# Key projection copied out by ScalarE, block-diagonal key operand built in two halves on VectorE and GpSimd

## The chip, the cores and the metric

The kernel runs on one core of one Trainium2 chip. Its time is device microseconds per execution. The kernel before has a median of 180.1 us over 2 runs (179.99 and 180.2). Everything below is in fp32 unless another type is named.

## The reference

One transformer layer over 8 batches of 256 tokens with 128 features. A small projection of a conditioning vector gives six modulation vectors per batch. Then

```
h = layernorm(x) * (1 + ca) + sa
x = x + ga * attention(h)          # 16 heads of 8, window of 32 keys to either side
h = layernorm(x) * (1 + cb) + sb
x = x + gb * experts(h)            # 8 experts of width 64, best 2 of the best 2 groups
```

In the attention Q, K and V are projections of `h`, the scores `Q K^T / sqrt(8)` are masked to the window, a softmax is taken over the keys, and the weighted values go through an output projection. The experts are gated by sigmoid scores with a bias used for the choice alone.

## The kernel before, in words

The kernel is written engine by engine, with semaphores by hand: each engine has one list of work, and `step(i)` on each engine runs for the batches i = 0 to 7. Three batches are in flight in one step. Step i does the scores and softmax of batch i, the end of the attention of batch i-1 (its second half of weighted values, output projection, residual, second norm, routing), the expert layer of batch i-2, and it prepares the projections of batch i+1 and the first norm of batch i+2. Instructions of one engine run in the order in which its list is written; nothing reorders them. Short names for the engines: PE is TensorE, DVE is VectorE, ACT is ScalarE, POOL is GpSimd.

**Keys.** A head has only 8 features, so four heads share a group of 32 partitions, and the four groups `hg` use four row groups of the PE array. The scores of a block of 32 keys (`kb`) use as weights a 32 x 128 block in which each of the four heads `g` of the group has its keys in columns of its own and zeros elsewhere. This block-diagonal operand is `k_bd` (128 partitions, 8 key blocks x 4 heads x 32 keys, 1024 elements in a partition). `project_qkv(b)` on PE (L571 to L574) writes K, transposed (features on partitions, 256 tokens), into PSUM bank W2, then Q and V into W0. `keep_k(b)` on DVE (L822 to L829) builds `k_bd` with one multiplication (L827): the keys, read from PSUM with a step of 8 elements and repeated for the four heads, times a 0/1 column of the constants (`C_HEAD`) that says to which head a partition belongs. It waits for the K product (`k_ps`) and for the scores of the batch before, which read `k_bd` last.

**Who waits for the keys.** `scores(i, 0)` on PE (L587, 40 matmuls of fp32 for each half of the queries) is the first work of step i; it waits for `k_ready` and for `q_ready`, the copy of Q by ACT (`keep_q`, L420). `transpose_o(i-1)` (L692), which writes bank W2 over the K product, waits for `k_ready` too.

**The lists around it.** At the end of step i:

- PE: `subtract_max(i, 1)` (L602), `down(i-2, 0)` (L679), `project_qkv(i+1)`, `down(i-2, 1)` (L679); then step i+1: `scores(i+1, 0)`, `weigh_values(i, 1)` (L619), `up(i-1, 0)` (L657 to L659), `transpose_o(i)` (L692), `subtract_max(i+1, 0)` (L602).
- DVE: `route_compare(i-1)` (the last instruction is `ebeat`, L875), `keep_k(i+1)` (L827), in step 0 `split_low` (L975), `gate_output(i-2)` (`y_g`, L959, which waits for `down(i-2, 1)`), `route_weights(i-1)` (`rank`, `wsel` L912, up to `cw` L919); then step i+1: `block_max` (L835), `row_maximum` (L846, `shift` L853), `normalise_o(i)` (`rden`, L936, which waits for `transpose_o(i)`).
- ACT: `exponentials(i, 1)` (L467, two of them), in steps 0 and 1 `keep_gates` (L449), `keep_q(i+1)` (L420), `keep_v(i+1)` (L426), `norm1_apply(i+2)` (L399); then step i+1: `keep_o(i)` (`o_t`, L474).
- POOL: `low_part(i-1)` (`h_lo`, L354), `scale_x(i+2)` (four small instructions, L317 to L324, on which `norm1_apply(i+2)` waits), `add_output(i-2)` (`out_sb`, L360, which waits for `y_g`), `scale_wo(i)` (`wo_g`, L335).
- SP issues all loads and stores but one; none of its work reads or writes K.

Before the steps, `keep_k(0)` stands on DVE between the constants and `norm1(1)`, and POOL runs `scale_x(0)` and `scale_x(1)`.

Of the kernel before, what the change touches and what calls it, by code (L numbers as in the profile page):

```python
# [31 lines left out]
KB = 32  # L32
# [5 lines left out]
QT = 2  # L38
# [70 lines left out]
def view(ap, dims):  # L109

    return bass.AP(ap.tensor, ap.offset, [list(ap.ap[0])] + [list(d) for d in dims])


def program(nc, x, wqkv, wo, gate_w, bias, w_gu, w_down, c_t, wmod, consts, v_spill, out):
    with ExitStack() as ctx:
        def sb(name, shape, dt=F32):
            return ctx.enter_context(nc.sbuf_tensor(name, shape, dt))

        def sem(name):
# [28 lines left out]

        q_sb = sb("q_sb", [128, S])

        k_bd = sb("k_bd", [128, NKB, G, KB])
        v_sb = sb("v_sb", [128, G, NT, NHG * DH])
        v_bd = sb("v_bd", [128, VB, NKB, NHG, VW])
# [64 lines left out]
        route_step, cw_ready, gate_a_ready, act_ready, yg_ready = (  # L218
            sem("route_step"), sem("cw_ready"), sem("gate_a_ready"), sem("act_ready"), sem("yg_ready"))

        h_ready, q_ready, k_ready, probs_ready, o_ready, ont_ready = (
            sem("h_ready"), sem("q_ready"), sem("k_ready"), sem("probs_ready"), sem("o_ready"), sem("ont_ready"))
        v_kept, v_spilled, v_ready, h2_hi_ready = sem("v_kept"), sem("v_spilled"), sem("v_ready"), sem("h2_hi_ready")
# [19 lines left out]
                step(i, i + 1 < B, i >= 1, i >= 2)  # L243

        ident = con[:, C_ID:C_ID + 128]

        def up_banks(b, t):

# [63 lines left out]
        @block.gpsimd  # L312
        def _(pool):
            def norm_scale(b, var, mv, veps, negm, step_done, rs, rs_done, used, sh, ready):

                wait(pool, var, b, NT, NT)
                nc.gpsimd.tensor_scalar(veps[:], mv[:, :, 1], EPS, None, ALU.add).then_inc(step_done, 1)  # L317
                wait(pool, ready, b, 1, 0)
                nc.gpsimd.tensor_scalar(negm[:], mv[:, :, 0], -1.0, None, ALU.mult).then_inc(step_done, 1)
                wait(pool, step_done, b, 2, 2)  # L320
                wait(pool, used, b, NT, 0)
                nc.gpsimd.tensor_tensor(rs[:], veps[:], minus_half[:], ALU.pow).then_inc(rs_done, 1)
                wait(pool, rs_done, b, 1, 1)
                nc.gpsimd.tensor_tensor(sh[:], negm[:], rs[:], ALU.mult).then_inc(ready, 1)  # L324

            def scale_x(b):
                norm_scale(b, ln1_var, mv1, veps1, negm1, eps1_step, rstd1, rstd1_step, xn1_ready, shift1, shift1_ready)

            def scale_wo(i):

                if i == 0:
                    pool.wait_ge(w_loaded, 5 * 16)
                pool.wait_ge(gate_row_ready, min(i // 2 + 1, 4))
                wait(pool, wo_ps, i, 1, 0)
                nc.gpsimd.tensor_tensor(wo_g[:], wo_sb[:], gate_row[:, i, 0, :], ALU.mult).then_inc(wog_ready, 1)  # L335

            def weigh_experts(b, t):

                wait(pool, cw_ready, b, 1, 1)
                wait(pool, act_ready, b, NT, t + 1)  # L340
                wait(pool, actt_ps, b, NT, 0)
                nc.gpsimd.tensor_tensor(  # L342
                    act_w[:, t, :].rearrange("p (e i) -> p e i", e=E),
                    act[:, t, :].rearrange("p (e i) -> p e i", e=E),
                    view(cw[:, t, :], [[1, E], [0, I]]), ALU.mult).then_inc(actw_ready, 1)

            def scale_x1(i):
                norm_scale(i, ln2_var, mv2, veps2, negm2, eps2_step, rstd2, rstd2_step, xn2_ready, shift2, shift2_ready)

            def low_part(i):  # L350

                wait(pool, h2_hi_ready, i, 1, 1)
                wait(pool, up_ps, i, NT, 0)
                nc.gpsimd.tensor_tensor(h2_lo[:], h2_t[:], h2_hi[:].bitcast(F32), ALU.subtract)\  # L354
                  .then_inc(h2_lo_ready, 1)

            def add_output(b):
                wait(pool, yg_ready, b, 1, 1)
                wait(pool, out_stored, b, 16, 0)
                nc.gpsimd.tensor_tensor(out_sb[:], y_g[:], x1[:, b % 2], ALU.add).then_inc(out_ready, 1)  # L360

            def step(i, pre, tail, ffn):
                if ffn:
                    weigh_experts(i - 2, 0)
                if tail:
                    scale_x1(i - 1)
                if ffn:
                    weigh_experts(i - 2, 1)
                if tail:
                    low_part(i - 1)  # L370
                if i + 2 < B:
                    scale_x(i + 2)
                if ffn:
                    add_output(i - 2)
                scale_wo(i)

            nc.gpsimd.memset(minus_half[:], -0.5).then_inc(zeroed, 1)
            nc.gpsimd.memset(v_bd[:], 0.0).then_inc(zeroed, 1)
            nc.gpsimd.memset(o_t[:], 0.0).then_inc(zeroed, 1)
            pool.wait_ge(zeroed, 3)  # L380
            scale_x(0)
            scale_x(1)
            steps(step)

            weigh_experts(B - 2, 0)
            scale_x1(B - 1)
            weigh_experts(B - 2, 1)
            low_part(B - 1)
            weigh_experts(B - 1, 0)
            add_output(B - 2)  # L390
# [3 lines left out]
        def _(act_e):  # L394
# [15 lines left out]
            def modulate_x(b):  # L410

                wait(act_e, xt_ps, b, 1, 1)
                wait(act_e, qv_ps, b, 1, 0)
                nc.scalar.activation(view(h_t[:, 0:1], BY_ROW), ps[:, W0, 0:S], ACT.Identity, scale=mod[:, CA, b:b + 1],
                                     bias=mod[:, SA, b:b + 1]).then_inc(h_ready, 1)

            def keep_q(b):
                wait(act_e, qv_ps, b, 1, 1)
# [68 lines left out]
            def step(i, pre, tail, ffn):  # L487
# [28 lines left out]
                if i < 2:  # L516
                    keep_gates(2 * i + 1)
                if pre:
                    keep_q(i + 1)
                    keep_v(i + 1)  # L520
                if i + 2 < B:
# [7 lines left out]
            act_e.wait_ge(mod1_ready, 2)  # L529
            modulate_x(0)  # L530
            act_e.wait_ge(zeroed, 3)
            keep_q(0)
            keep_v(0)
            norm1_apply(1)
# [19 lines left out]
        def _(pe):  # L554
# [22 lines left out]

            def scores(i, t):
                if t == 0:
                    wait(pe, k_ready, i, 1, 1)  # L580
                    wait(pe, q_ready, i, 1, 1)
                wait(pe, probs_ready, i, PARTS, t * NPAIR)
                for n, (kb, lo, hi) in enumerate(key_blocks(t)):
# [99 lines left out]
            def transpose_o(i):  # L683
# [1 line left out]
                wait(pe, o_ready, i, 2, 2)  # L685
                wait(pe, ex_ready, i - 1, 1, 1)
                if i + 1 < B:
                    wait(pe, k_ready, i + 1, 1, 1)
                for t in range(NT):
                    for pair in range(2):  # L690
                        at = (t * 2 + pair) * 128
# [117 lines left out]
        def _(dve):  # L809
# [10 lines left out]
                wait(dve, x_loaded[b % XBUF], b // XBUF, 16, 16)  # L820
                norm_stats(b, x_sb[:, b % XBUF], stats1, ln1_stat, mv1, ln1_var, rstd1_step)

            def keep_k(b):

                wait(dve, k_ps, b, 1, 1)
                wait(dve, scores_ps, b, QT * NHG, 0)
                nc.vector.tensor_tensor(k_bd[:], view(ps[:, W2, 0:1], [[1, NKB], [0, G], [NKB, KB]]),  # L827
                                        view(con[:, C_HEAD:C_HEAD + 1], [[0, NKB], [1, G], [0, KB]]),
                                        ALU.mult).then_inc(k_ready, 1)  # L829

            def block_max(i, t):

# [160 lines left out]
            def step(i, pre, tail, ffn):  # L993
# [17 lines left out]
                if tail:  # L1011
                    route_compare(i - 1)
                if pre:
                    keep_k(i + 1)
                if i == 0:
                    split_low()
                if ffn:
# [1 line left out]
                if tail:  # L1019
# [22 lines left out]
            dve.wait_ge(zeroed, 3)  # L1042
            nc.vector.tensor_copy(view(v_bd[:, 0, 0, 0, G * DH:G * DH + 1], [[VW, VB * NKB * NHG], [1, G]]),
                                  view(con[:, C_DEN:C_DEN + 1], [[0, VB * NKB * NHG], [1, G]])).then_inc(dens_made, 1)
            keep_k(0)
            norm1(1)
            steps(step)

# [51 lines left out]
```

## Time and profile before

| | |
|---|---|
| median of the runs | 180.1 us |
| the profiled execution, its own time | 178.7 us |
| its span, first to last instruction | 176.9 us |
| PE busy | 150.1 us (85%) |
| PE weight loads busy | 128.6 us (73%) |
| DVE busy | 128.0 us (72%) |
| ACT busy | 89.5 us (51%) |
| POOL busy | 54.8 us (31%) |
| chain that ended last | PE 55%, DVE 24%, issue 9%, ACT 8%, POOL 2% |
| mean granted TensorE clock | 0.942 |

A busy share is the time in which an engine executes anything; the chain that ended last is followed back from the last instruction, at each step to what released it. "issue" in it is time in which the engine waited for nothing that the profile shows. Times in the views count from the start of the span; the execution's own time is 1.8 us longer than the span. This execution is 1.4 us shorter than the median of the runs.

### The profile page before, as it was taken

The page shows a single profiled execution, that of the slowest core. Times are in us where ns is not written, and L with a number is a line of the kernel's source. Part 1 is how long each engine was busy: PE and PEld are TensorE (multiplying, and loading weights), DVE is VectorE, ACT ScalarE, POOL GpSimd, SP SyncE. Part 2 cuts the span into 40 slices and gives each one's busy share as a digit, 9 for nine tenths or more (in the row PEclk, how much of TensorE's full clock was granted, in tenths as well). Part 3 has the DMA queues.
Part 4 walks back from the last instruction along what each step waited for, and adds up shares of the span by engine and source line. Part 5 has one row for each costly group of instructions (what it writes and reads, how often), then busy time and mean ns, then how long its engine had stood idle before and what let it go on. Part 6 is the DMA issues. An engine that isn't in the chain of part 4 may idle for free.

```text
span 176.9 us, 5001 instructions
## 1 busy us (share of the span) xinstructions
PE 150.1 (85%) x1948; PEld 128.6 (73%) x1948; DVE 128.0 (72%) x350; ACT 89.5 (51%) x175; POOL 54.8 (31%) x109
## 2 busy tenths in 40 slices
PE   0486895686998999899989998998999899968964
PEld 0364794665786998699869977996899689846753
DVE  2149232856687989899989998999799979771582
ACT  3313146543855684568447653856482837434221
POOL 6230300002402542345143705360532062254030
PEclk9996569999999999999999999999999999985599
DMA  5924300251024103500440142014102420100002
GB/s 149 259 76 41 44 0 0 33 32 33 0 38 27 30 4 41 73 14 9 41 74 4 25 28 39 6 32 31 32 0 33 24 39 0 33 2 0 0 0 59
DMA packets 47430, 6.21 MB, mean 35 GB/s; under 512 B 42416, under 2 KB 47024, under 8 KB 47408
## 3 DMA queue, kind: packets, MB, share of 16 engines
q1 hardware_dynamic: 47264, 5.90, 21.4%
q8 instruction: 15, 0.25, 0.6%
q14 instruction: 7, 0.06, 0.1%
q10 hardware_dynamic: 144, 0.00, 0.0%
HBM read 3.81 MB, written 2.10 MB: 33 GB/s over the span
## 4 chain that ended last, share of the span: by engine, by line
PE 55%; DVE 24%; issue 9%; ACT 8%; POOL 2%; DMA 1%; ACTq 0%; POOLq 0%; DVEq 0%
PE ps L587 8%; PE ps L619 8%; PE ps L679 7%; DVE blkmax L835 6%; PE ps L672 4%; PE ps L558 4%; PE ps L602 3%; PE ps L706 3%; DVE shift L853 2%; PE ps L571 2%; PE ps L657 2%; PE ps L659 2%; PE ps L658 2%; PE ps L630 2%; DVE wsel L912 2%
## 5 line engine op out<-in xcount | busy, mean ns | idle before, releaser
L835 DVE TRANSPOSE_TENSOR_REDUCE blkmax<-ps 128x44 f32<-128x1408 f32 x16 | 26.3, 1643 | 6.1 <-PE ps L594 6.1
L342 POOL TENSOR_TENSOR act_w<-act,cw 128x512 f32<-128x512 f32 x15 | 15.7, 1045 | 47.8 <-issue 33.5
L467 ACT ACTIVATE probs<-ps 128x704 f32<-128x704 f32 x32 | 23.1, 754 | 4.5 <-PE ps L602 3.7
L587 PEld LDWEIGHTS ps<-q_sb,k_bd 32*128 32x128 f32 x640 | 20.4, 195 | 6.6 <-issue 3.1
L619 PE MATMUL ps<-probs,v_bd 128*36 128x64 f32 (+2 forms) x640 | 24.2, 233 | 0.4 <-issue 0.4
L587 PE MATMUL ps<-q_sb,k_bd 32*128 32x96 f32 (+2 forms) x640 | 22.4, 282 | 2.5 <-DVE k_bd L827 1.0
L619 PEld LDWEIGHTS ps<-probs,v_bd 128*36 128x36 f32 x640 | 22.1, 118 | 2.8 <-issue 1.8
L679 PE MATMUL ps<-wd_sb,act_t 128*128 128x128 f32 x128 | 17.6, 286 | 0.7 <-ACT act_t L484 0.7
L474 ACT ACTIVATE o_t<-ps 36x512 f32<-36x512 f32 x16 | 9.5, 593 | 16.8 <-PE ps L619 16.6
L827 DVE TENSOR_TENSOR k_bd<-ps,con 128x1024 f32<-128x1024 f32 x8 | 9.8, 1224 | 10.9 <-PE ps L571 9.6
L679 PEld LDWEIGHTS ps<-wd_sb,act_t 128*128 128x128 f32 x128 | 16.8, 201 | 1.1 <-ACT act_t L484 0.9
L480 ACT ACTIVATE tanh_g<-ps 128x512 f32<-128x512 f32 x16 | 9.6, 597 | 15.7 <-PE ps L659 15.7
L602 PE MATMUL ps<-shift,quad_ones 128*128 128x384 f32 x64 | 15.9, 372 | 1.5 <-DVE shift L853 1.5
L657 PE MATMUL ps<-w_hi,h_hi 128*128 128x512 f32 x32 | 15.0, 469 | 0.0
L927 DVE SCALAR_TENSOR_TENSOR gate_a<-tanh_g,ps 128x512 f32<-128x512 f32 x16 | 10.9, 681 | 4.0 <-issue 1.8
L658 PE MATMUL ps<-w_lo,h_hi 128*128 128x512 f32 x32 | 13.6, 424 | 0.0
L659 PE MATMUL ps<-w_hi,h_lo 128*128 128x512 f32 x32 | 13.4, 420 | 0.0
L317 POOL TENSOR_SCALAR veps<-mv 128x2 f32<-128x2 f32 x16 | 4.0, 252 | 28.6 <-DVE mv L817 28.2
L354 POOL TENSOR_TENSOR h_lo<-h_t,h_hi 128x256 fp32r<-128x256 f32 x8 | 5.9, 741 | 21.8 <-ACT h_hi L439 21.8
L853 DVE TENSOR_TENSOR shift<-row_max,con 128x256 fp32r<-128x256 f32 x32 | 12.2, 422 | 0.6
L399 ACT ACTIVATE xn<-x,shift,rstd 128x128 f32<-128x128 f32 x16 | 7.0, 486 | 10.4 <-POOL shift L324 10.4
L602 PEld LDWEIGHTS ps<-shift,quad_ones 128*128 128x128 f32 x64 | 10.8, 197 | 1.9 <-DVE shift L853 1.6
(98 smaller groups left out, 278.8 us busy)
## 6 DMA issues: line engine op xcount, KB each, us to landing
x_sb<-x SPq DMA_DIRECT2D x8, 128.0 KB, 2.2
v_spill<-v_sb SPq DMA_DIRECT2D x8, 128.0 KB, 2.3
v_bd<-v_spill SPq DMA_DIRECT2D x32, 32.0 KB, 2.8
out<-out_sb SPq DMA_DIRECT2D x7, 128.0 KB, 2.5
wgu_sb<-w_gu SPq DMA_DIRECT2D x1, 512.0 KB, 4.0
wm_sb<-wmod SPq DMA_DIRECT2D x1, 256.0 KB, 4.1
wd_sb<-w_down SPq DMA_DIRECT2D x1, 256.0 KB, 5.9
con<-consts SPq DMA_DIRECT2D x1, 244.0 KB, 3.6
```

What stands on the lines that cost most here:

```text
L342: nc.gpsimd.tensor_tensor(act_w[:, t, :].rearrange("p (e i) -> p e i", e=E), act[:, t, :].rearrange("p (e i) -> p e i", e=E), view(cw[:, t ...
L467: nc.scalar.activation(probs[:, t, hgs, cols], ps[:, hgs, cols], ACT.Exp, scale=float(DH) ** -0.5).then_inc(probs_ready, 1)
L587: nc.tensor.matmul(view(ps[:, hg, at:at + 1], [[(QBT - 1) * KB, hi - lo + 1], [1, KB]]), k_bd[rows, kb].rearrange("p g k -> p (g k)"), vie ...
L602: last = nc.tensor.matmul(ps[:, hg, 0:CELLS * KB], quad_ones[:], view(shift[:, hg, 0:1], [[0, 3], [1, QBT * KB]]), start=False, stop=True, ...
L619: last = nc.tensor.matmul(ps[p0:p0 + VW, OB, c0 + lo * KB:c0 + (hi + 1) * KB], v_bd[:, i % VB, kb, hg, :], view(probs[:, t, hg, at:at + 1] ...
L657: nc.tensor.matmul(ps[:, bank, :], h2_hi[:, tok], w_hi[:, w], start=True, stop=False)
L658: nc.tensor.matmul(ps[:, bank, :], h2_hi[:, tok], w_lo[:, w], start=False, stop=False)
L659: last = nc.tensor.matmul(ps[:, bank, :], h2_lo[:, tok], w_hi[:, w], start=False, stop=True)
L679: last = nc.tensor.matmul(ps[:, down_bank(b, t), t * D:(t + 1) * D], act_t[:, t, c, :], wd_sb[:, c, :], start=(c == 0), stop=(c == NC_ - 1))
L835: nc.vector.tensor_reduce(blkmax[:, t, :, live(t):live(t) + LIVE], view(ps[:, 0, live(t) * KB:live(t) * KB + 1], [[BANK, NHG], [KB, LIVE], ...
L853: nc.vector.tensor_tensor(shift[:, pair * PAIR:(pair + 1) * PAIR].rearrange("p h (q k) -> p (h q) k", k=KB), view(row_max[:, pair * PAIR, ...
L927: nc.vector.scalar_tensor_tensor(out=gate_a[:], in0=tanh_g[:], scalar=1.0, in1=ps[:, up_banks(b, t)[0], :], op0=ALU.add, op1=ALU.mult).the ...
```

## The change

ACT copies the K product from PSUM into a new SBUF tensor `k_sb` (`keep_k`, ahead of `keep_q` in each step) and signals `k_kept`. The multiplication that builds `k_bd` is split by heads: DVE builds heads 0 and 1 and POOL heads 2 and 3 (`spread_k` on both, 128 x 512 each), both from `k_sb` and the constants, both waiting for `k_kept`. `scores(i, 0)` waits for both halves. `transpose_o(i-1)`, and with it the next use of bank W2, now waits for `k_kept` instead of `k_ready`. On DVE the half stands where the whole stood. On POOL it stands between `low_part(i-1)` and `scale_x(i+2)`, and before the steps between `scale_x(0)` and `scale_x(1)`.

```diff
+        def k_part(b, lo, hi):
+
+            return (k_bd[:, :, lo:hi, :], view(k_sb[:, 0:1], [[1, NKB], [0, hi - lo], [NKB, KB]]),
+                    view(con[:, C_HEAD + lo:C_HEAD + lo + 1], [[0, NKB], [1, hi - lo], [0, KB]]))
...
(POOL)
+            def spread_k(b):
+
+                wait(pool, k_kept, b, 1, 1)
+                wait(pool, scores_ps, b, QT * NHG, 0)
+                dst, src, head = k_part(b, G // 2, G)
+                nc.gpsimd.tensor_tensor(dst, src, head, ALU.mult).then_inc(k_ready, 1)
...
                 if tail:
                     low_part(i - 1)
+                if pre:
+                    spread_k(i + 1)
                 if i + 2 < B:
                     scale_x(i + 2)
...
             scale_x(0)
+            pool.wait_ge(consts_loaded, 16)
+            spread_k(0)
             scale_x(1)
...
(ACT)
+            def keep_k(b):
+                wait(act_e, k_ps, b, 1, 1)
+                wait(act_e, k_ready, b, 2, 0)
+                nc.scalar.activation(k_sb[:], ps[:, W2, 0:S], ACT.Copy).then_inc(k_kept, 1)
...
                 if pre:
+                    keep_k(i + 1)
                     keep_q(i + 1)
                     keep_v(i + 1)
...
             act_e.wait_ge(zeroed, 3)
+            keep_k(0)
             keep_q(0)
...
(PE, scores)
-                    wait(pe, k_ready, i, 1, 1)
+                    wait(pe, k_ready, i, 2, 2)
...
(PE, transpose_o)
-                    wait(pe, k_ready, i + 1, 1, 1)
+                    wait(pe, k_kept, i + 1, 1, 1)
...
(DVE)
-            def keep_k(b):
-
-                wait(dve, k_ps, b, 1, 1)
+            def spread_k(b):
+
+                wait(dve, k_kept, b, 1, 1)
                 wait(dve, scores_ps, b, QT * NHG, 0)
-                nc.vector.tensor_tensor(k_bd[:], view(ps[:, W2, 0:1], [[1, NKB], [0, G], [NKB, KB]]),
-                                        view(con[:, C_HEAD:C_HEAD + 1], [[0, NKB], [1, G], [0, KB]]),
-                                        ALU.mult).then_inc(k_ready, 1)
+                dst, src, head = k_part(b, 0, G // 2)
+                nc.vector.tensor_tensor(dst, src, head, ALU.mult).then_inc(k_ready, 1)
```

## Rows read from the trace of the kernel before

**Rows 1.** The chain that ended last, step 3 into 4: start, us, work

```profile
82.21 0.91 PE ps L679 x8
...
87.06 0.76 DVE shift L853 x2
...
87.83 0.37 DVE rden L936
```

**Rows 2.** PE in order of time, same stretch: start, us, engine, line, operation, tiles

```profile
83.04 1.32 PE L587 MATMUL ps<-q_sb,k_bd 32*128 32x64 f32 x40
...
87.29 0.51 PE L692 MATMUL ps<-con,o_t 100*128 100x100 f32 x4
```

**Rows 3.** DVE in order of time, same stretch; in brackets idle time and releaser

```profile
81.76 1.22 DVE L827 TENSOR_TENSOR k_bd<-ps,con 128x1024 f32<-128x1024 f32 x1
83.14 0.42 DVE L959 TENSOR_TENSOR y_g<-ps,gate_row 128x256 f32<-128x256 f32 x1 [0.15 <-PE ps L679]
...
83.89 0.51 DVE L912 SCALAR_TENSOR_TENSOR wsel<-rank,score 128x16 f32<-128x16 f32 x1
```

**Rows 4.** ACT in order of time, same stretch

```profile
80.28 1.40 ACT L467 ACTIVATE probs<-ps 128x704 f32<-128x704 f32 x2
82.25 0.38 ACT L420 ACTIVATE q_sb<-ps 128x256 f32<-128x256 f32 x1 [0.56 <-PE ps L574]
82.53 0.38 ACT L426 ACTIVATE v_sb<-ps 128x256 f32<-128x256 f32 x1
83.09 0.88 ACT L399 ACTIVATE xn<-x_sb,shift,rstd 128x128 f32<-128x128 f32 x2 [0.18 <-POOL shift L324]
85.89 1.21 ACT L474 ACTIVATE o_t<-ps 36x512 f32<-36x512 f32 x2 [1.93 <-PE ps L619]
```

**Rows 5.** POOL in order of time, same stretch

```profile
81.28 0.34 POOL L317 TENSOR_SCALAR veps<-mv 128x2 f32<-128x2 f32 x1
...
83.64 0.73 POOL L360 TENSOR_TENSOR out_sb<-y_g,x 128x256 f32<-128x256 f32 x1 [0.65 <-DVE y_g L959]
```

**Rows 6.** One line's instructions: duration ns min/median/max, first and last start us

```profile
L912 DVE SCALAR_TENSOR_TENSOR wsel<-rank,score x8: 174/510/511, 49.1 to 168.7; 128x16 f32<-128x16 f32 x8
...
L827 DVE TENSOR_TENSOR k_bd<-ps,con x8: 1224/1224/1225, 9.6 to 133.1; 128x1024 f32<-128x1024 f32 x8
```

**Rows 7.** DVE and POOL in order of time, step 1

```profile
46.12 0.27 DVE L875 TENSOR_TENSOR ebeat<-allowed 128x112 f32<-128x112 f32 x1
...
46.18 0.80 POOL L354 TENSOR_TENSOR h_lo<-h_t,h_hi 128x256 fp32r<-128x256 f32 x1 [4.98 <-ACT h_hi L439]
```

**Rows 8.** Groups by line and shape: count, busy us, mean ns, idle before

```profile
L342 POOL TENSOR_TENSOR act_w<-act,cw 128x512 f32<-128x512 f32 x15 | 15.7, 1045 | 47.8 <-issue 33.5 <-DVE act L931 7.5 <-DVE cw L919 6.9
...
L360 POOL TENSOR_TENSOR out_sb<-y_g,x 128x256 f32<-128x256 f32 x7 | 5.1, 727 | 8.4 <-DVE y_g L959 8.4
...
L335 POOL TENSOR_TENSOR wo_g<-wo_sb,gate_row 128x128 f32<-128x128 f32 x8 | 3.7, 458 | 6.9 <-ACT gate_row L449 6.9
...
L1061 DVE TENSOR_TENSOR act_w<-act,cw 128x512 f32<-128x512 f32 x1 | 0.7, 691 | 0.0
```

**Rows 9.** Batches 0 to 2, in order of time, by engine

```profile
11.90 1.32 PE L587 MATMUL ps<-q_sb,k_bd 32*128 32x64 f32 x40 [0.62 <-ACT q_sb L420]
...
29.70 1.23 DVE L827 TENSOR_TENSOR k_bd<-ps,con 128x1024 f32<-128x1024 f32 x1 [5.94 <-PE ps L571]
...
31.06 0.70 PE L587 MATMUL ps<-q_sb,k_bd 32*128 32x64 f32 x16 [0.52 <-DVE k_bd L827]
...
47.28 0.61 ACT L449 ACTIVATE gate_row<-ps 128x512 f32<-128x512 f32 x1
...
48.84 0.41 PE L587 MATMUL ps<-q_sb,k_bd 32*128 32x64 f32 x5 [0.52 <-DVE k_bd L827]
```

**Rows 10.** Windows: length; busy us (count) of PE, PEld, DVE, ACT, POOL; clock, DMA share, GB/s

```profile
17.00:22.00 5.00, 4.15 (x64) 3.37 (x64) 1.56 (x5) 1.27 (x2) 1.35 (x4) 0.50 0.38 45
27.00:31.00 4.00, 1.88 (x11) 1.42 (x10) 1.30 (x2) 2.27 (x6) 0.00 (x0) 1.00 0.00 0
```

More of the change, by code:

```diff
@@ L149, in program @@
         q_sb = sb("q_sb", [128, S])
+        k_sb = sb("k_sb", [128, S])
         k_bd = sb("k_bd", [128, NKB, G, KB])
@@ L219, in program @@
             sem("route_step"), sem("cw_ready"), sem("gate_a_ready"), sem("act_ready"), sem("yg_ready"))
+        k_kept = sem("k_kept")
         h_ready, q_ready, k_ready, probs_ready, o_ready, ont_ready = (
@@ L1013, in step @@
                 if pre:
-                    keep_k(i + 1)
+                    spread_k(i + 1)
                 if i == 0:
@@ L1044, in _ @@
                                   view(con[:, C_DEN:C_DEN + 1], [[0, VB * NKB * NHG], [1, G]])).then_inc(dens_made, 1)
-            keep_k(0)
+            spread_k(0)
             norm1(1)
```

## The prediction

> **What bounds the kernel now.** I read the chain of waits first, then each engine in order of time over one turn of the loop (step 3 into step 4; L827 stands once in each batch, eight times from 9.6 to 133.1 us [rows 6], and five of the eight, in steps 2 to 6, lie in a loop that repeats as here). The chain runs along PE up to the last `down` matmuls, which end at 82.21 + 0.91 = 83.12, then over to DVE, whose routing and maxima end in `shift` at 87.82, and `rden` at 87.83 starts the next piece [rows 1]. Two things are to be seen around the key operand.
>
> First, DVE wins nothing by a shorter key step. It finished `k_bd` at 81.76 + 1.22 = 82.98 and was then idle 0.15 us until PE's `down` released `y_g` at 83.14 [rows 3]. Time taken off L827 lengthens that idle stretch.
>
> Second, the keys arrive just in time. PE starts the scores at 83.04 [rows 2], 0.06 us behind `k_bd`; at that moment PE is only finishing `down`. What follows on PE has no slack either: scores, weighted values, `o_t` on ACT at 85.89, released by PE after 1.93 us of idleness [rows 4], then `transpose_o` (L692), which ends at 87.29 + 0.51 = 87.80 [rows 2], against `rden` at 87.83 [rows 1]. So the two ways from 83.1 to 87.8, by DVE and by PE and ACT, end 0.02 us apart. A later key operand goes into the end one for one; an earlier one brings nothing.
>
> **The change, part by part.**
>
> *ACT's copy.* The K product was there by 81.76, when L827 began without a wait [rows 3]. ACT's exponentials end at 80.28 + 1.40 = 81.68, and it then idles 0.56 us until Q is ready at 82.25 [rows 4]. The copy moves 256 elements out of PSUM, as L420 does in 0.38 us. Successive ACT instructions overlap by 0.1 us (the Q copy is 0.38 long from 82.25, and the V copy starts at 82.53), so it runs from 81.58 to 81.96. It fits into the idle stretch and delays no Q; its cost is the 0.2 us by which the multiplication starts later. Were the idle stretch gone, 0.38 would go onto `q_sb`.
>
> *DVE's half.* 128 x 512 with both operands in SBUF is what L1061 does in 0.69 us [rows 8]. From 82.00 to 82.69 alone: 0.29 before the whole was done, with nothing gained from it but idleness ahead of `y_g`. Queued behind its wait for `k_kept` is only `y_g`.
>
> *POOL's half.* No row has POOL reading with a step of 8 elements. From below: L342, also 512 elements with one operand repeated, 1.05 us. From above: four times L335 (128 elements, 0.458), 1.83. Twice L360 (256 elements, 0.727) is 1.45 [rows 8]. It lies in the middle, and L360 streams both operands, which I take as nearest to an operand that cannot be read densely: 1.45.
>
> *Whether the halves run side by side.* They don't, by this trace. `wsel` on DVE works on 16 elements and takes 174 ns at its fastest, 510 at its median [rows 6]. In the slow case it starts at 83.89 and ends at 84.40, while POOL's `out_sb` runs from 83.64 to 84.37 [rows 3, 5]: it ends 0.03 after POOL does. Both multiply or compare two operands from SBUF. The other way round, `h_lo` on POOL takes 0.80 where the same size elsewhere takes 0.73, and overlaps for 0.21 us with DVE's `ebeat`, which ends at 46.39 [rows 7, 8]: of the overlap 0.07 is lost, so the first 0.14 or so of a POOL instruction needs nothing from SBUF. The K halves are both of that kind, released by one semaphore, and before the change L827 read PSUM. The Trainium skill, SBUF — State Buffer, under "SBUF: two separate sides", has the same pair of engines share one port as an exclusive lock, so that whichever starts second fully blocks. By that rule the sum is the one below; if only such short instructions as `wsel` were held, it would be the first rival's. No run so far shows two long ones meeting.
>
> DVE then goes first: `y_g` starts 0.02 behind PE's `down`, while `out_sb` starts 0.08 behind the end of `y_g` at 83.56 [rows 1, 3, 5]; I take 0.04 and 0.08 behind ACT's copy. POOL ends at 82.69 + 1.45 - 0.14 = 84.00. With 0.06 from operand to scores as at 82.98 and 83.04, PE starts at 84.06 in place of 83.04: **1.02 late**. Were POOL first, it would end at 82.04 + 1.45 = 83.49 and DVE at some 84.05, with the same result; `y_g` would slip, but behind it the scores are late by as much.
>
> *What POOL's queue passes on.* `scale_x(i+2)` stood at 81.28 and let ACT's norm begin at 83.09 [rows 4, 5], 1.81 later. Behind POOL's half it begins at 84.08, the norm at 85.89, ending at 86.77. `keep_o`, next on ACT, is now released at 85.89 + 1.02 = 86.91, so this is covered by 0.14 us; if DVE's small two-operand instructions hold POOL up, up to that much more shows. `out_sb` and `wo_g` move to some 85.9 to 87.1 and are awaited later. `wsel` loses its stall, on a way that is no longer the later one.
>
> *Step 1 (batch 2).* ACT has `keep_gates` until 47.89 [rows 9]; copy 47.79 to 48.17, DVE 48.21 to 48.90, POOL to 48.90 + 1.31 = 50.21, scores at 50.27 against 48.84: 1.43.
> *Step 0 (batch 1).* K was released at 29.70 and ACT is free; copy to 30.10, DVE 30.14 to 30.83, POOL to 32.14, scores 0.13 after it as before (31.06 against 30.93), at 32.27: 1.2. Here `split_low`, another long two-operand instruction of DVE, is queued behind DVE's half; if it gets in before POOL, up to 1.2 more, once.
> *Batch 0.* Copy from 9.6 to 9.98, DVE to 10.71, POOL to 12.02, scores at 12.1 against 11.90, where Q was awaited [rows 6, 9]: 0.2. SP's queue is passed nowhere, and PE's new wait in `transpose_o` is for something earlier than before.
>
> **Sum.** 5 x 1.02 + 1.43 + 1.2 + 0.2 = 7.9 us. The profiled execution is 178.7 us, so 186.6; it stands 1.4 under the median of 180.1, so **188.0**. With POOL's half at 1.05 each term loses 0.4 (batch 0 its 0.2): 185.0. With 1.83 each of the eight gains 0.38: 191.0.
>
> **Rivals.**
>
> 1. *The halves run side by side*, chance 0.2. Then POOL ends at 82.04 + P and the scores start 0.06 later, P - 0.94 late in the five steps, and by the same working P - 0.75 in step 0 and P - 0.53 in step 1. With P = 1.05 that is 0.55 + 0.30 + 0.52 = 1.4, or 181.5, not slower; with 1.45, 2.55 + 0.70 + 0.92 = 4.2, or 184.3. It stays within 2% up to P = 1.37. For it: the two engines write and read different places, and only 16-element instructions have been seen to wait. Against it: their wait lasts to POOL's end, not for a share.
> 2. *The clock falls as well*, chance 0.08. PE gets an idle stretch of some 1 us in each turn and 1.7 in steps 0 and 1. For it: between 17 and 22 us the granted clock is 0.50 with PE busy 4.15 of 5 us. Against: between 27 and 31 it is 1.00 with PE busy 1.88 of 4 [rows 10]. A stretch of 4 to 5 us at the lower of the two levels costs up to half of itself: 188.0 + 2.3 = 190.3.
> 3. *DVE's relief counts after all*, chance 0.05. Its place is `y_g` to `rden`: 1.22 - 0.69 = 0.53 for the key step and 0.34 for the stall of `wsel`, at most 0.87 a turn, 180.1 - 5 x 0.87 = 175.7. It needs the keys in time (POOL's half under 0.94) and `y_g` not bound to PE; the 0.15 us of idleness behind L827 speaks against it.
>
> The Trainium skill, GPSIMD Engine Reference, "Performance pitfalls for Q7 kernels", says that POOL pays about 2.9 in place of 1.9 cycles an element for SBUF reads with steps over 8 bytes. An estimate by that page, from L342 without its first 0.14: 0.14 + 0.91 x 1.53 = 1.53, which would add 0.08 in eight places, 188.6. No row here shows such a read.
>
> **How the numbers follow.** The forecast, halves in turn, has 0.62, its own range 185.0 to 191.0. 0.05 is left for what I don't see. The range 183.0 to 191.0 leaves out the fast half of rival 1 (0.1), rival 3 (0.05) and some 0.05 above. About 2%, 3.6 us, is what a measurement of this kernel tells from no change. Slower than 183.7: the forecast, rival 2, half of rival 1: 0.80. Within 2%: the other half and the rest: 0.15. Faster: 0.05.
>
> **What would show it.** In the trace after: ACT's copy between L467 and `q_sb`, with `q_sb` no later behind the Q product; DVE's half some 0.69 long if first; POOL's half ending about 1.3 after DVE's half, or its duration stretched by as much as they overlap; the first scores of each step released by POOL, some 1.0 us behind the end of `down`; `o_t` late by the same. POOL's half ending before 83.5 on this scale would make the forecast wrong, as would a `rden` still released by DVE alone: then the two ways had slack that these rows hide.

## The result, and the profile after

The changed kernel takes 191.89 us (median of 11 runs, 190.82 to 193.78), the kernel before 180.14 beside it (10 runs, 178.78 to 181.82): 1.0642 times as long, 95% interval 1.0597 to 1.0688. It is slower, as forecast, by 11.75 us where 7.9 were forecast, and lies above the range of 183 to 191. The profiled execution takes 191.24 us, its span is 189.4.

The repeating turn first. ACT in order of time, the same place in the loop as [rows 4]:

```profile
88.65 1.39 ACT L490 ACTIVATE probs<-ps 128x704 f32<-128x704 f32 x2
89.92 0.39 ACT L438 ACTIVATE k_sb<-ps 128x256 f32<-128x256 f32 x1
90.61 0.38 ACT L443 ACTIVATE q_sb<-ps 128x256 f32<-128x256 f32 x1 [0.29 <-PE ps L599]
...
94.05 0.88 ACT L417 ACTIVATE xn<-x_sb,shift,rstd 128x128 f32<-128x128 f32 x2 [2.79 <-POOL shift L331]
95.45 1.21 ACT L497 ACTIVATE o_t<-ps 36x512 f32<-36x512 f32 x2 [0.52 <-PE ps L644]
```

The copy L438 sits in the idle stretch between the exponentials and Q, and Q still waits for PE: the copy costs ACT nothing. DVE, then POOL, at the same place (beside [rows 3] and [rows 5]):

```profile
90.40 2.15 DVE L853 TENSOR_TENSOR k_bd<-k_sb,con 128x512 f32<-128x512 f32 x1 [0.31 <-DVE ebeat L899]
92.48 0.41 DVE L983 TENSOR_TENSOR y_g<-ps,gate_row 128x256 f32<-128x256 f32 x1
...
93.21 0.17 DVE L936 SCALAR_TENSOR_TENSOR wsel<-rank,score 128x16 f32<-128x16 f32 x1
```

```profile
90.39 1.31 POOL L338 TENSOR_TENSOR k_bd<-k_sb,con 128x512 f32<-128x512 f32 x1 [0.83 <-ACT k_sb L438]
```

POOL and DVE start on their halves within 0.01 us of each other. POOL is done after 1.31 us, at 91.70; DVE needs 2.15, to 92.55. `wsel` has lost its stall (0.17 against 0.51 in [rows 3]), which helps nobody. PE at the same place, beside [rows 2]:

```profile
90.40 1.06 PE L704 MATMUL ps<-wd_sb,act_t 128*128 128x128 f32 x8
92.61 1.32 PE L612 MATMUL ps<-q_sb,k_bd 32*128 32x64 f32 x40 [1.15 <-DVE k_bd L853]
```

`down` ends at 91.46, and the scores, released by DVE's half, start 1.15 us later. Over all batches, one line each (duration ns min/median/max, first and last start):

```profile
L853 DVE TENSOR_TENSOR k_bd<-k_sb,con x8: 1075/2150/2156, 10.1 to 145.3; 128x512 f32<-128x512 f32 x8
...
L338 POOL TENSOR_TENSOR k_bd<-k_sb,con x8: 1306/1314/2140, 10.2 to 145.3; 128x512 f32<-128x512 f32 x8
```

The two shortest DVE halves, 1.08 and 1.10, belong to batches 0 and 1, where DVE was first and POOL's half took 2.10 and 2.14.

Where the loss arises is read best from the start of the first scores of a batch, batches 0 to 3 and 7 of the kernel after (41.20 is the second half of the scores of batch 1):

```profile
12.55 1.32 PE L612 MATMUL ps<-q_sb,k_bd 32*128 32x64 f32 x40 [1.26 <-POOL k_bd L338]
...
32.98 1.32 PE L612 MATMUL ps<-q_sb,k_bd 32*128 32x64 f32 x40 [1.81 <-POOL k_bd L338]
...
41.20 2.41 PE L612 MATMUL ps<-q_sb,k_bd 32*128 32x32 f32 x40
...
54.44 1.32 PE L612 MATMUL ps<-q_sb,k_bd 32*128 32x64 f32 x40 [2.12 <-DVE k_bd L853]
...
74.31 1.32 PE L612 MATMUL ps<-q_sb,k_bd 32*128 32x64 f32 x40 [1.15 <-DVE k_bd L853]
...
147.54 1.32 PE L612 MATMUL ps<-q_sb,k_bd 32*128 32x64 f32 x40 [1.14 <-DVE k_bd L853]
```

and the second half for batch 1, then the first scores of batches 3 and 7, of the kernel before (the others stand in [rows 2, 9]):

```profile
38.20 1.34 PE L587 MATMUL ps<-q_sb,k_bd 32*128 32x32 f32 x40
...
65.94 0.81 PE L587 MATMUL ps<-q_sb,k_bd 32*128 32x64 f32 x20
...
134.37 0.81 PE L587 MATMUL ps<-q_sb,k_bd 32*128 32x64 f32 x20
```

| batch | start before | start after | later by | added since the batch before | forecast |
|---|---|---|---|---|---|
| 0 | 11.90 | 12.55 | 0.65 | 0.65 | 0.2 |
| 1 | 31.06 | 32.98 | 1.92 | 1.27 | 1.2 |
| 2 | 48.84 | 54.44 | 5.60 | 3.68 | 1.43 |
| 3 | 65.94 | 74.31 | 8.37 | 2.77 | 1.02 |
| 4 | 83.04 | 92.61 | 9.57 | 1.20 | 1.02 |
| 7 | 134.37 | 147.54 | 13.17 | 3 x 1.20 | 3 x 1.02 |
| end of span | 176.9 | 189.4 | 12.5 | -0.7 | 0 |

The turns that repeat come out at 1.20 in place of 1.02. Batches 2 and 3 carry 4.0 us more than was forecast for them, and only 0.4 of that is a longer wait for the keys. Three stretches of those steps, busy us and count of PE, PEld, DVE, ACT, POOL, then the granted clock, DMA share and GB/s; first after, then before:

```profile
36.00:41.00 5.00, 2.76 (x14) 2.09 (x14) 1.93 (x6) 3.29 (x7) 0.00 (x0) 0.83 0.37 22
41.00:46.00 5.00, 5.00 (x82) 4.50 (x82) 3.77 (x12) 0.88 (x2) 1.35 (x4) 0.50 0.10 30
56.00:61.00 5.00, 5.00 (x53) 4.32 (x48) 2.85 (x5) 2.54 (x5) 0.20 (x1) 0.66 0.48 31
```

```profile
36.00:41.00 5.00, 3.98 (x84) 3.10 (x84) 3.15 (x12) 1.79 (x3) 1.15 (x3) 1.00 0.54 52
41.00:46.00 5.00, 3.44 (x36) 2.84 (x32) 3.19 (x13) 3.24 (x7) 0.20 (x1) 1.00 0.01 3
56.00:61.00 5.00, 5.00 (x99) 4.26 (x98) 4.58 (x12) 1.81 (x4) 3.34 (x6) 1.00 0.09 26
```

After the change TensorE runs at its lower level (1.2 GHz) for much of 36 to 46 and again of 56 to 61; in the profiled execution of before it holds the higher one (2.4 GHz) there. The matmuls agree: the 40 of the second half of the scores take 2.41 us at 41.20 after, and 1.34 at 38.20 before.

### The profile page after: what moved, and what is told of

Same layout as the page of the kernel before. It is cut to its first block, busy times and chain, and to the rows that moved or that the text cites. A ratio compares the mean times of both kernels' runs of the same rounds, so it can differ in the third digit from the quotient of the medians.

```text
span 189.4 us, 5032 instructions
## 1 busy us (share of the span) xinstructions
PE 152.1 (80%) x1948; PEld 130.3 (69%) x1948; DVE 134.8 (71%) x350; ACT 92.0 (49%) x183; POOL 70.0 (37%) x117
## 4 chain that ended last, share of the span: by engine, by line
PE 46%; issue 16%; DVE 16%; ACT 14%; POOL 5%; DMA 1%; ACTq 0%; POOLq 0%; DVEq 0%
PE ps L612 11%; PE ps L644 10%; DVE k_bd L853 7%; PE ps L682 4%; ACT probs L490 4%; PE ps L684 3%; PE ps L683 3%; PE ps L731 3%; ACT h_t L456 2%; POOL k_bd L338 2%; ACT act_t L507 2%; PE ps L583 2%; PE ps L724 2%; DVE o_n L964 2%; ACT on_t L482 1%
## 5 line engine op out<-in xcount | busy, mean ns | idle before, releaser
L612 PE MATMUL ps<-q_sb,k_bd 32*128 32x96 f32 (+2 forms) x640 | 23.4, 291 | 11.8 <-DVE k_bd L853 7.9
L612 PEld LDWEIGHTS ps<-q_sb,k_bd 32*128 32x128 f32 x640 | 21.4, 203 | 16.3 <-DVE k_bd L853 9.0
L644 PE MATMUL ps<-probs,v_bd 128*36 128x64 f32 (+2 forms) x640 | 26.0, 243 | 0.0
L644 PEld LDWEIGHTS ps<-probs,v_bd 128*36 128x36 f32 x640 | 23.7, 124 | 2.6 <-issue 1.6
L853 DVE TENSOR_TENSOR k_bd<-k_sb,con 128x512 f32<-128x512 f32 x8 | 15.1, 1885 | 13.9 <-ACT k_sb L438 10.4
L338 POOL TENSOR_TENSOR k_bd<-k_sb,con 128x512 f32<-128x512 f32 x8 | 12.1, 1514 | 26.8 <-ACT k_sb L438 26.8
L417 ACT ACTIVATE xn<-x_sb,shift,rstd 128x128 f32<-128x128 f32 x16 | 7.0, 485 | 22.6 <-POOL shift L331 22.6
L704 PE MATMUL ps<-wd_sb,act_t 128*128 128x128 f32 x128 | 16.7, 276 | 0.7 <-ACT act_t L507 0.7
L704 PEld LDWEIGHTS ps<-wd_sb,act_t 128*128 128x128 f32 x128 | 15.9, 191 | 1.0 <-ACT act_t L507 0.9
```

The lines of the kernel that those rows point to most:

```text
L338: nc.gpsimd.tensor_tensor(dst, src, head, ALU.mult).then_inc(k_ready, 1)
L612: nc.tensor.matmul(view(ps[:, hg, at:at + 1], [[(QBT - 1) * KB, hi - lo + 1], [1, KB]]), k_bd[rows, kb].rearrange("p g k -> p (g k)"), vie ...
L644: last = nc.tensor.matmul(ps[p0:p0 + VW, OB, c0 + lo * KB:c0 + (hi + 1) * KB], v_bd[:, i % VB, kb, hg, :], view(probs[:, t, hg, at:at + 1] ...
L704: last = nc.tensor.matmul(ps[:, down_bank(b, t), t * D:(t + 1) * D], act_t[:, t, c, :], wd_sb[:, c, :], start=(c == 0), stop=(c == NC_ - 1))
L853: nc.vector.tensor_tensor(dst, src, head, ALU.mult).then_inc(k_ready, 1)
```

## The experiments

All edits are to the changed kernel unless another is named. Theory A: the two halves take turns, since each reads two operands from SBUF, and the read with a step of 8 elements makes each half dearer. Theory F: the idle stretches that the late keys leave on TensorE bring the lower clock in steps 1 and 2.

**1. Keys copied in key-block order, so that both halves read densely (e1_dense).**

```diff
-nc.scalar.activation(k_sb[:], ps[:, W2, 0:S], ACT.Copy)
+nc.scalar.activation(k_sb[:], view(ps[:, W2, 0:1], BY_ROW), ACT.Copy)
...
-view(k_sb[:, 0:1], [[1, NKB], [0, hi - lo], [NKB, KB]])
+view(k_sb[:, 0:1], [[KB, NKB], [0, hi - lo], [1, KB]])
```

> ScalarE writes k_sb in the order of the key blocks, so both halves read it densely; nothing else differs from the changed kernel. Theory A (the read with a step of 32 bytes is what makes VectorE's half 1.07 us alone and GpSimd's 1.31): VectorE's half falls to about 0.7 us of its own and GpSimd's to 1.05 to 1.27, they still take turns, both are done 1.6 to 1.8 us after the copy instead of 2.16, the scores wait 0.4 to 0.5 us less in each of 8 batches: 187 to 188 us if the clock falls twice as in the changed kernel, 184 if it does not. Rival B (the 1.07 comes from two SBUF operands or from the way k_bd is written): both halves keep 1.07 and 1.31, 191.5 us.

Measured: 186.39 us, ratio 1.0322 (1.0259 to 1.0385). One turn, POOL, then DVE, and last DVE's half of batch 0, where DVE was first:

```profile
105.23 1.04 POOL L338 TENSOR_TENSOR k_bd<-k_sb,con 128x512 f32<-128x512 f32 x1 [0.83 <-ACT k_sb L438]
...
105.25 1.58 DVE L853 TENSOR_TENSOR k_bd<-k_sb,con 128x512 f32<-128x512 f32 x1 [0.31 <-DVE ebeat L899]
...
10.09 0.69 DVE L853 TENSOR_TENSOR k_bd<-k_sb,con 128x512 f32<-128x512 f32 x1 [3.68 <-ACT k_sb L438]
```

By themselves the halves now take 0.69 and 1.04 in place of 1.08 and 1.31, as theory A has it; rival B falls. They still take turns: DVE is done 0.56 after POOL, and the scores wait 0.55 us in a turn in place of 1.15. The time is under the 187 to 188 expected with two falls of the clock; this trace has one (0.84 and 0.50 in the two stretches from 36 to 46 us).

**2. DVE's half from PSUM (e2_dve_psum).**

```diff
-dst, src, head = k_part(b, 0, G // 2)
+dst, _, head = k_part(b, 0, G // 2)
+src = view(ps[:, W2, 0:1], [[1, NKB], [0, G // 2], [NKB, KB]])
```

> VectorE's half reads the keys from PSUM again, still after ScalarE's copy; GpSimd's half stays as it is. Theory A (two instructions with two SBUF operands each take turns, and the step costs VectorE only in SBUF): VectorE's half 0.7 us, GpSimd's 1.31, side by side, both done 1.35 us after the copy; the scores wait some 0.4 us behind the last matmuls of down in each turn instead of 1.15: 184 us without falls of the clock, up to 187 with them. Rival C (the engines slow each other whatever they read, or the step slows VectorE anywhere): the later half still ends more than 2 us after the copy, 190 to 192 us.

Measured: 183.93 us, ratio 1.0195 (1.0123 to 1.0266). All eight halves on each engine (count | busy, mean ns | idle before):

```profile
L854 DVE TENSOR_TENSOR k_bd<-ps,con 128x512 f32<-128x512 f32 x8 | 5.5, 692 | 12.7 <-ACT k_sb L438 9.3 <-issue 1.9 <-DVE ebeat L900 1.6
...
L338 POOL TENSOR_TENSOR k_bd<-k_sb,con 128x512 f32<-128x512 f32 x8 | 10.5, 1308 | 27.1 <-ACT k_sb L438 27.1
```

With one operand in PSUM both run undisturbed side by side, DVE's in 692 ns with the same step of 8 elements. Changing only the memory of one operand gives back 8.0 us of 11.75; the scores wait 0.29 us in a turn in place of 1.15, and the clock falls once, between 36 and 46 us (0.67 and 0.65). Rival C falls.

**3. Both halves on DVE, none on POOL (e3_dve_both).**

```diff
 (DVE, behind its half)
+dst, src, head = k_part(b, G // 2, G)
+nc.vector.tensor_tensor(dst, src, head, ALU.mult).then_inc(k_ready, 1)
 (POOL's spread_k returns at once)
```

> VectorE does both halves from k_sb, one after the other; GpSimd does none. Theory A: 1.07 us each, both done about 2.1 us after the copy, as late as in the changed kernel, and the five late turns cost the same 1.2 us each; GpSimd's queue is as before the change, so in steps 0 and 1 the first norm and o_t are not held up. If the falls of the clock there came from that hold-up, 187 to 188 us; if they came from the late keys, 191. Rival B' (1.07 is contention with GpSimd): 0.7 us each, 183 us.

Measured: 190.32 us, ratio 1.0529 (1.0434 to 1.0624). The two halves on DVE:

```profile
L850 DVE TENSOR_TENSOR k_bd<-k_sb,con 128x512 f32<-128x512 f32 x8 | 8.7, 1084 | 13.7 <-ACT k_sb L435 10.3 <-issue 1.9 <-DVE ebeat L898 1.6
L852 DVE TENSOR_TENSOR k_bd<-k_sb,con 128x512 f32<-128x512 f32 x8 | 8.5, 1063 | 0.0
```

1.08 and 1.06 us with POOL out of the way: the price is that of the read, not of contention (rival B' falls). The scores then wait 1.06 us in each turn for the second half. The clock fell in step 1 here too (0.50 between 41 and 46 us), so POOL's queue is not what brings that on.

**4. Batches 1 and 2 with the multiplication of before (e4_early_whole).**

```diff
 (DVE, b in (1, 2): waits for k_ps, multiplies all 1024 from PSUM; ACT and POOL do nothing for these)
```

> In steps 0 and 1 (batches 1 and 2) the keys are made as before the change, in one VectorE multiplication from PSUM; batches 0 and 3 to 7 as in the changed kernel. Theory A (the part of the loss that was not foreseen comes from steps 0 and 1, where the clock falls to its lower level): no lower clock between 36 and 61 us beyond that of the kernel before, the five later turns keep their 1.2 us each: 0.65 + 6.0 above the kernel before, 186 to 187 us. Rival D (the excess is spread over all turns, and the clock falls anyway): 189 to 191 us.

Measured: 186.60 us, ratio 1.0339 (1.0274 to 1.0404), the time of theory A, but not by its way. Two stretches as above:

```profile
36.00:41.00 5.00, 4.34 (x46) 3.56 (x47) 2.33 (x10) 1.79 (x3) 0.26 (x2) 0.68 0.47 32
41.00:46.00 5.00, 4.25 (x66) 3.66 (x63) 2.85 (x6) 1.44 (x3) 1.09 (x3) 0.64 0.09 26
```

The clock fell in step 1 although the keys of batches 1 and 2 were as early as before, so "no lower clock" was wrong. What is left late there is batch 0, by 0.65. This speaks against theory F as it stands.

**5. The copy alone (e5_copy_alone).**

```diff
 (DVE, all batches: waits for k_kept, multiplies all 1024 from PSUM; POOL does nothing)
```

> Only the first part of the change: ScalarE copies the keys to k_sb, VectorE then does the whole multiplication as before, from PSUM, but waits for the copy (nothing reads k_sb); GpSimd does none. Theory A: the copy itself delays nothing, but the multiplication starts about 0.5 us after the copy does, later than before by 0.2 to 0.3 us in each of the five repeating turns, 0.5 in step 0 and 0.7 in step 1, 2.5 us in all: 182.5 us, or up to 185 if the clock falls in step 1 as it did in the four experiments before. Rival E (ScalarE's copy itself takes time from the end): more than 0.5 us a turn.

Measured: 183.02 us, ratio 1.0199 (1.0162 to 1.0236). The first scores of batch 3 on PE:

```profile
69.38 1.32 PE L613 MATMUL ps<-q_sb,k_bd 32*128 32x64 f32 x40 [0.33 <-DVE k_bd L856]
```

The scores wait 0.33 us for the operand in each turn: the copy costs by the later start of the multiplication and not by itself. Rival E falls. The clock fell in step 1 here too, with the readings of experiment 4 (0.68 and 0.64 from 36 to 46 us).

**6. Both remedies, dense and PSUM (e7_psum_dense).** The edits of 1 and 2 together.

> Both remedies: k_sb in the order of the key blocks (GpSimd reads it densely), VectorE's half from PSUM after the copy, so that the halves need not take turns. Theory A: VectorE's half 0.69, GpSimd's 1.04 side by side, both done 1.1 us after the copy, scores some 0.1 us later than before in each turn: 181 to 182 us without a fall of the clock in step 1, 183 with one. Rival C: 186 us.

Measured: 182.20 us, ratio 1.0104 (1.0039 to 1.0169).

```profile
L854 DVE TENSOR_TENSOR k_bd<-ps,con 128x512 f32<-128x512 f32 x8 | 5.5, 692 | 15.0 <-ACT k_sb L438 10.4 <-issue 3.0 <-DVE ebeat L900 1.6
...
L338 POOL TENSOR_TENSOR k_bd<-k_sb,con 128x512 f32<-128x512 f32 x8 | 8.3, 1040 | 28.0 <-ACT k_sb L438 28.0
```

One turn on DVE:

```profile
102.75 0.42 DVE L984 TENSOR_TENSOR y_g<-ps,gate_row 128x256 f32<-128x256 f32 x1 [0.40 <-PE ps L704]
```

This is the best version of the idea, and still not faster than before. Its scores repeat every 17.26 us (from 85.48 to 137.25 in three turns); before it was 17.11 (83.04 to 134.37). In these turns the scores no longer wait for the keys, and DVE waits 0.40 us for `down` ahead of `y_g`. In step 1 the clock is at 0.71 between 46 and 51 us, although the scores of batches 1 and 2 wait only 0.2 us longer than before (0.71 and 0.77 against 0.52).

**7. One late key in the kernel before (e8_late_key).**

```diff
 (before.py, DVE, step 0)
+wait(dve, k_ps, 1, 1, 1)
+split_low()
 keep_k(1)
-split_low()
```

> The kernel before the change with one thing moved: in step 0 VectorE does split_low (1.2 us) between the K product and the multiplication of the keys, so that the keys of batch 1 alone are 1.15 us later. Theory F (one late start of the scores in step 0 is enough to let the clock fall to its lower level in step 1): 1.15 us plus about 2 us for the fall, 183 to 184 us, with the lower clock between 36 and 48 us in its trace. Rival G (the late start costs itself alone, the falls of the clock come whatever is done): 181.3 us.

Measured: 182.66 us, ratio 1.0210 (1.0134 to 1.0287).

```profile
46.00:51.00 5.00, 5.00 (x30) 4.90 (x28) 2.40 (x11) 3.49 (x6) 1.79 (x4) 0.73 0.00 0
...
11.96 2.36 PE L587 MATMUL ps<-q_sb,k_bd 32*128 32x64 f32 x40 [0.62 <-ACT q_sb L420]
...
32.64 1.32 PE L587 MATMUL ps<-q_sb,k_bd 32*128 32x64 f32 x40 [1.58 <-DVE k_bd L827]
```

The scores of batch 1 wait 1.58 us in place of 0.52 [rows 9]. This single late start costs 2.7 us by the medians, and the clock is at 0.73 between 46 and 51. The time lies nearer to theory F's 183 to 184 than to rival G's 181.3. But this execution differs from that of before in one thing more: its first scores of batch 0 took 2.36 us, not 1.32 [rows 9], although the two kernels do the same up to there. So its trace alone doesn't put the fall down to the late key.

**8. The kernel before once more (b1_before).**

> The kernel before the change once more, for a second trace of it. Rival G (the clock falls in step 1 in some executions of any of these kernels, and the profiled execution of before was one without): a lower clock between 36 and 48 us here too, with a time of 180 to 182 us. Theory F (only the late keys bring it): the same clock as in the first trace, 178.7 to 180 us.

Measured: 178.87 us, 0.9971 of before (0.994 to 1.0002); its trace shows a clock of 1.00 from 36 to 61 us again. Two traces of before without a fall there, against rival G; other executions of it, which went without a trace, took up to 182.0 us, so that some with a fall can't be excluded.

**9 to 11. Matmuls of no use in TensorE's idle time (e9_fill, e11_fill_short, e12_fill_more).**

```diff
+def fill(bank, n):
+    for _ in range(n):
+        nc.tensor.matmul(ps[:, bank, 0:256], ident, view(wqkv_sb[:, 0, 0:1], [[1, 256]]), start=True, stop=True)
 (scores(i, 0), i >= 1, ahead of the wait for k_ready)
+wait(pe, probs_ready, i, PARTS, 0)
+fill(0, {1: 3, 2: 4}.get(i, 2))        # in e9_fill {1: 8, 2: 9}, 5
 (step 1, ahead of transpose_o)
+fill(W1, 3)                            # in e9_fill 7
 (step 1, ahead of transpose_x1 and behind it, e12_fill_more alone)
+fill(W1, 2)
+fill(W1, 1)
```

> The changed kernel with matmuls of no use put into TensorE's idle time where it waits for the keys (8 of 128x256 in step 1, 9 in step 2, 5 in each later step, into a score bank that is written afresh afterwards) and for o_t in step 1 (7, into bank W1); all of them end before what TensorE waits for. Theory F (the idle stretches that the late keys leave bring the lower clock between 36 and 61 us): the clock stays at its higher level there, the time falls by the 3.6 us that the two falls cost, to 188 us. Rival G (the falls come whatever is done): 191 to 192 us, or more where the matmuls delay something.

Measured: 200.31 us, ratio 1.1169 (1.1061 to 1.1277). A miss of mine in size: each of these matmuls stands in the trace as two records, 16 of 3.62 us in all for the 8 in step 1, so they outlasted what they were to fill. Its time says nothing; its clock fell between 46 and 56 us (0.84 and 0.82).

> As the run with matmuls of no use in TensorE's idle time, with their number set by what that run showed one to take (0.45 us, as each is done in two passes): 3 in step 1, 4 in step 2, 2 in each later step ahead of the scores, and 3 ahead of transpose_o in step 1, so that none ends after what TensorE waits for. Theory F (the idle stretches bring the lower clock between 36 and 61 us): the clock stays at its higher level there, 188 to 189 us. Rival G (it falls all the same): 191 to 192 us.

Measured: 190.68 us, ratio 1.0587 (1.0507 to 1.0668).

```profile
36.00:41.00 5.00, 4.04 (x40) 2.88 (x42) 2.19 (x7) 3.11 (x6) 0.00 (x0) 1.00 0.35 21
46.00:51.00 5.00, 5.00 (x22) 5.00 (x23) 1.89 (x10) 3.10 (x6) 0.73 (x1) 0.50 0.00 0
```

The clock held up to 45.6 us and fell behind the next idle stretches (1.24 and 0.75 us), which had not been filled; the second fall was gone. The time is within the uncertainty of the changed kernel's. What theory F had expected here, no lower clock from 36 to 61 us and 188 to 189 us, did not come.

> As the run before it, with three more matmuls of no use in step 1, two ahead of transpose_x1 (TensorE idle for 1.24 us there) and one ahead of logits (0.75). In the run before it the clock stayed high up to 45.6 us, where the idle stretches had been filled, and fell behind those two. Theory F (an idle stretch of that kind is what brings the fall): no lower clock from 27 to 66 us, 188.5 to 189 us, which is the changed kernel without its two falls. Rival G (a fall comes in step 1 or 2 in any case): a lower clock later, 190.7 us.

Measured: 189.31 us, ratio 1.0549 (1.0479 to 1.0618).

```profile
36.00:41.00 5.00, 4.03 (x43) 2.88 (x38) 2.93 (x6) 3.18 (x7) 0.79 (x3) 1.00 0.46 28
41.00:46.00 5.00, 4.82 (x95) 4.07 (x96) 4.11 (x13) 1.44 (x3) 1.35 (x4) 1.00 0.11 30
46.00:51.00 5.00, 4.69 (x33) 3.93 (x33) 2.07 (x11) 3.95 (x8) 0.80 (x1) 1.00 0.00 0
51.00:56.00 5.00, 4.58 (x84) 3.87 (x84) 3.88 (x8) 1.91 (x6) 3.67 (x6) 1.00 0.18 30
56.00:61.00 5.00, 4.35 (x44) 3.37 (x39) 4.12 (x8) 3.73 (x7) 0.05 (x1) 1.00 0.46 28
...
33.98 1.32 PE L619 MATMUL ps<-q_sb,k_bd 32*128 32x64 f32 x40 [0.54 <-POOL k_bd L338]
...
72.18 1.32 PE L619 MATMUL ps<-q_sb,k_bd 32*128 32x64 f32 x40 [0.27 <-DVE k_bd L866]
```

No lower clock is left in steps 1 and 2, and the time is 2.6 us under the changed kernel's median; by the ratios it is 1.7 (0.009, about as much as their joint uncertainty of 0.008). The trace gives the price of the falls more sharply: from the first scores of batch 1 to those of batch 3 it takes 38.20 us (72.18 - 33.98), the changed kernel 41.33 (74.31 - 32.98), so 3.1 less, with the keys as late as there. The traced execution as a whole took 190.84, only 0.4 less than that of the changed kernel, as it lost 1.0 ahead of batch 1 and 1.7 behind the first scores of batch 7.

So TensorE's idle time in step 1 has to do with the fall, and with it filled the fall is gone. That the part of it which the late keys add brings the fall, as theory F has it, is not shown: with that part filled the clock fell all the same (experiment 10), and the two stretches filled only here stand in the kernel before as well (0.81 and 0.75 us), without a fall in its traces.

**12. POOL's order swapped in step 0 (e10_swap0).**

```diff
 (POOL, step 0)
+scale_x(2)
 spread_k(1)
-scale_x(2)
```

> The changed kernel with GpSimd's order swapped in step 0 alone: scale_x(2) ahead of its half of the keys of batch 1, as it was before the change. Theory H (in step 0 GpSimd's half holds up scale_x, with it ScalarE's norm and, behind that, o_t by 0.5 us): o_t of batch 0 starts right behind the last weighted values, TensorE's idle stretch ahead of transpose_o shrinks from 1.8 to 1.3 us, 191.3 us, and less by up to 2 if the fall of the clock that follows depends on it. Rival: no difference, 191.9 us.

Measured: 190.35 us, ratio 1.0626 (1.0549 to 1.0702), in time no difference from the changed kernel that can be told. First ACT and PE in the changed kernel, then PE with the swap:

```profile
35.55 0.88 ACT L417 ACTIVATE xn<-x_sb,shift,rstd 128x128 f32<-128x128 f32 x2 [3.69 <-POOL shift L331]
36.33 1.19 ACT L497 ACTIVATE o_t<-ps 36x512 f32<-36x512 f32 x2
...
37.58 0.56 PE L717 MATMUL ps<-con,o_t 100*128 100x100 f32 x4 [1.80 <-ACT o_t L497]
```

```profile
37.90 0.56 PE L719 MATMUL ps<-con,o_t 100*128 100x100 f32 x4 [1.31 <-ACT o_t L499]
```

In the changed kernel `o_t` starts 0.55 late behind the norm that waited 3.69 us for POOL, and PE idles 1.80 us; with the swap it is 1.31. The hold-up, which the prediction worked out for the repeating turn alone and held to be covered, is real in step 0, where it makes 0.5 us; in the repeating turn it is covered, as `o_t` there waits 0.52 us for PE and not for the norm.

## Why the prediction was wrong

**Right: what bounds the kernel.** A late key went into the end one for one (1.15 us of idle PE in a turn, 1.20 in the period), and in experiment 6, where the scores no longer wait for the keys, nothing is gained.

**Right: the halves in turn.** Experiments 1 and 2 show it. The rule cited for this from the Trainium skill, SBUF — State Buffer, "SBUF: two separate sides", is borne out for long instructions too, apart from a short overlap: were the second instruction blocked for the whole of the first, DVE would be done 1.31 + 1.07 = 2.38 us after the start, and it took 2.15, so some 0.2 of it ran beside POOL's. With DVE first POOL took 2.10. Which goes first I had wrong in six batches of eight; as forecast, it made little difference.

**Wrong in size: DVE's half, "what L1061 does in 0.69 us".** This is the first step that failed. L1061 reads densely. The half reads `k_sb` with a step of 8 elements, and takes 1.06 to 1.08 (experiment 3). I saw that step for POOL and not for DVE, whose old instruction had the same step, but in PSUM, where it costs nothing (692 ns in experiment 2). POOL's half was forecast at 1.45 and took 1.31, so that both were done 2.16 us after their start, and not 2.00. They started 1.06 before the end of `down`, where L827 had started 1.36 before it: 0.30 later, not 0.24. Together that is 1.24 for the forecast 1.02, of which 1.20 shows in a turn: 5 x 0.18 = 0.9 us, 0.25 more in batches 1 and 2, and 0.45 in batch 0, where POOL was done at 12.30 in place of 12.02 and the scores came 0.25 behind it in place of 0.08. That is 1.6 us. The Trainium skill, Advanced Engine Details and Errata, "SBUF Cachelines", speaks of a penalty where each access falls on another line of 16 bytes; it gives no price. I had not weighed it: here it is 1.08 against 0.69 on DVE and 1.31 against 1.04 on POOL. The estimate for POOL by the Trainium skill, GPSIMD Engine Reference, "Performance pitfalls for Q7 kernels", 1.53, was too high: the step added a quarter (1.31 against 1.04), not a half.

**Wrong: the clock's fall, left out of the sum and given a chance of 0.08 as rival 2.** This is the second step, and the larger one. The prediction argued against a fall from one stretch with the clock at 1.00 and TensorE busy 1.88 of 4 us. The idle stretches ahead of the scores of batches 1 and 2 were forecast at some 1.7 us and became 1.8 and 2.1, and the clock fell twice, between 36 and 46 and again between 56 and 61. Of the added 3.68 and 2.77, 1.6 and 1.2 are late keys (1.43 and 1.02 with 0.18 more each). The other 3.6 are the two falls and the hold-up of `o_t`, which the sum had at nothing and which makes 0.5. So some 3.1 us are the falls in this trace, the same as experiment 11 (e12_fill_more) gives by its trace; by its times they are worth 1.7 to 2.6. Rival 2 had one fall, at 2.3.

Added up over the two traces: the span grew by 12.5 where 7.9 were forecast. Of the 4.6 between them 1.6 are the keys' lateness, 3.1 the falls and 0.5 the hold-up, less 0.7 in the last part. There the clock falls in both traces, for a shorter time after the change (0.50 between 160 and 165 us before, 0.66 between 175 and 180 after).

**Open.** Why the clock falls isn't settled. Each profiled execution of a version with a late key has a fall in step 1, and that of the changed kernel one in step 2 as well; the exception is the one in which all these idle stretches were filled. But experiment 4 has a fall with the keys of steps 0 and 1 in time, and each version has a single trace (the kernel before has two). The executions differ from early on, too: the first scores of batch 0 take 1.32 us in the traces of before, of the changed kernel and of experiments 6, 8, 9 and 10, and about 2.36 in the others. The changed kernel and the kernel before are therefore compared alike; that a fall never comes in the kernel before is not shown.

No version here beats the kernel before. The rows of experiment 6 say why this step gives nothing: `y_g` waits for PE (0.40 us) whatever DVE saves, and the scores start when `down` ends.

## What to carry to other kernels

Before work is split between VectorE and GpSimd, see whether both parts read two operands from SBUF: here they then ran one behind the other, and the split cost more than it saved; an operand left in PSUM avoided that. A read pattern that was free in PSUM need not be so in SBUF, so lay the copy out densely while it is made. And where a wait on TensorE is lengthened in a thinly filled stage, put a fall of the clock into the sum as a term with its price, and not aside as an unlikely rival.

## What the runs showed of the hardware that was not expected

A VectorE multiplication of 128 x 512 in fp32 with one operand read from SBUF in steps of 32 bytes took 1.06 to 1.08 us, dense 0.69, and with the same step from PSUM 0.69; GpSimd took 1.31 with the step and 1.04 without.

The record of the granted clock can miss a slow stretch. In the run with the copy alone it stands at 1.00 from 17 to 22 us while 40 score matmuls take 2.41 us there (1.34 in later steps). In the kernel before the 40 like them take 2.41 too, and there the record stands at 0.50 [rows 10]. First the run with the copy alone, then the kernel before (a row of its chain):

```profile
17.00:22.00 5.00, 4.15 (x49) 3.33 (x50) 1.64 (x11) 1.41 (x2) 1.35 (x4) 1.00 0.38 46
...
19.44 2.41 PE L613 MATMUL ps<-q_sb,k_bd 32*128 32x32 f32 x40 [0.85 <-ACT probs L491]
```

```profile
18.32 2.41 PE ps L587 x40
```

So the duration of like matmuls is to be read beside the clock.
